# Graph attention with its running maximum kept from group to group, and the first loads of three later stages issued earlier

## What was changed

In **attention**, three things. The table of maxima is gone: the maximum of the group before (`mnew` of the neighbouring buffer) is carried on, and `reset`, which is minus a very large number where a group begins a new bin and 0 elsewhere, is added first. `reset` is made once, ahead of the steps, with one matmul (`fresh`) and four small VectorE instructions. The maximum's high half and the maximum itself are now two equal instructions that don't wait for each other. The high half of the scores is rounded by ScalarE. And the three compute engines do the parts of a step in a new order.

```diff
-                    v.tensor_copy(at[0], e[s1][:, :, :]).then_inc(high, 1)
+                    nc.scalar.activation(spread_at(s1, 0), e[s1][:, :, :], ACT.Copy).then_inc(high, 1)
...
+                def running_maximum(out, done):
+                    v.scalar_tensor_tensor(out=out, in0=mnew[s3][:, :], scalar=reset[:, bass.ds(g2, 1)], in1=tmax[:, :],
+                                           op0=ALU.add, op1=ALU.max).then_inc(done, 1)
...
-                    v.tensor_tensor(mnew[:, :], tmax[:, :], m, ALU.max).then_inc(mnew_ready, 1)
-                    dve.wait_ge(mnew_ready, g2 + 1)
                     wait_positive(dve, me_ready, g2)
-                    v.tensor_copy(mparts[:, 0, :], mnew[:, :]).then_inc(m_high, 1)
+                    running_maximum(mparts[:, 0, :], m_high)
+                    running_maximum(mnew[s2][:, :], mnew_ready)
                     dve.wait_ge(m_high, g2 + 1)
...
-                    v.tensor_tensor(drop[:, :], m, mnew[:, :], ALU.subtract).then_inc(drop_ready, 1)
-                    dve.wait_ge(drop_ready, g2 + 1)
-                    v.tensor_scalar(m, mnew[:, :], 0.0, None, ALU.add).then_inc(m_kept, 1)
+                    v.scalar_tensor_tensor(out=drop[:, :], in0=mnew[s3][:, :], scalar=reset[:, bass.ds(g2, 1)], in1=mnew[s2][:, :],
+                                           op0=ALU.add, op1=ALU.subtract).then_inc(drop_ready, 1)
```

The two CASTs, the TENSOR_SCALAR and the load of the bin's number are gone; the score `e` is now the last work before `tmax`. Further up in VectorE's step the products of tiles 0 and 1 (`f`) moved ahead of `z`, the first instruction that needs the newest gather. On TensorE the four transposes into `pT` moved from the head of a step to behind the sums of tiles 0 and 1:

```diff
-                if 0 in parts:
-                    pe.wait_ge(away_ready, t + 1)
-                    wait_positive(pe, ohT_ready, t)
-                    for k in range(K):
-                        ins = nc.tensor.transpose(pT[:, k * P:(k + 1) * P], away[u][:, k, :], c["identb"][:, :])
-                    ins.then_inc(turned, 1)
                 if 3 in parts:
                     wait_positive(pe, acc_done, g)
                     sums(g, range(ON_DVE))
                 if 0 in parts:
                     bin0 = bin_of(pe, t)
+                    pe.wait_ge(away_ready, t + 1)
+                    wait_positive(pe, ohT_ready, t)
+                    for k in range(K):
+                        ins = nc.tensor.transpose(pT[:, k * P:(k + 1) * P], away[u][:, k, :], c["identb"][:, :])
+                    ins.then_inc(turned, 1)
```

In the **mixture** the 12 loads move from the stage's start into the layer norm two stages earlier, behind that stage's own two loads:

```diff
             def _(sp):
                 load_gate(sp)
+                if ahead is not None:
+                    ahead(sp)
...
-                    layer_norm(nc, "ln1", c, x_res, xnT, side=side1(1), gate=gate)
+                    layer_norm(nc, "ln1", c, x_res, xnT, side=side1(1), gate=gate, ahead=m.load)
```

More of the change, by code:

```diff
@@ L317, in of, with layer_norm @@
         return self.logits[:, t * self.experts:(t + 1) * self.experts]
-def layer_norm(nc, name, c, x_res, xnT, table=None, add=False, side=None, fill=None, gate=None, stats=None, between=None):
+def layer_norm(nc, name, c, x_res, xnT, table=None, add=False, side=None, fill=None, gate=None, stats=None, between=None, ahead=None):
     SL, BEHIND = 5, 2
@@ L1115, in _ @@
         def _(pe):
-            pe.wait_ge(ready, 12)
+            pe.wait_ge(fresh_ready, 2)
+            nc.tensor.matmul(psum[:, 0:GROUPS], c["ones"][0:1, 0:P], fresh[:, :], start=True, stop=True).then_inc(fresh_spread, 1)
+            pe.wait_ge(ready, 13)
             def step(t, i, u, parts):
@@ L1799, in routed, with load @@
         token = S.sb("token", [P, NT], I32)
+        two = range(2)
+        w1 = [S.sb(f"w1{u}", [P, 2, HID]) for u in two]
+        w2 = [S.sb(f"w2{u}", [P, 2, HID]) for u in two]
+        w3 = [S.sb(f"w3{u}", [P, HID // P, D]) for u in two]
+        w_s = [[S.sem(f"w{n}_loaded{u}") for n in range(3)] for u in two]
+        v1 = a["L1_ffn_w1"].rearrange("e (k p) n -> e p k n", p=P)
+        v2 = a["L1_ffn_w2"].rearrange("e (k p) n -> e p k n", p=P)
+        v3 = a["L1_ffn_w3"].rearrange("e (k p) n -> e p k n", p=P)
+        def load(sp, dest, view, e, sem):
+            sp.dma_start(dest[:, :, :], view[bass.ds(e, 1)].rearrange("o p k n -> (o p) k n")).then_inc(sem, 16)
         with Stage(nc, "pick") as s:
@@ L1845, in routed, with _ @@
             block = s.block()
+            @block.sync
+            def _(sp):
+                for u in two:
+                    e = sp.value_load(expert[0:1, u:u + 1], min_val=0, max_val=EX1 - 1)
+                    for n, (w, view) in enumerate(((w1, v1), (w2, v2), (w3, v3))):
+                        load(sp, w[u], view, e, w_s[u][n])
             @block.tensor
@@ L1898, in routed @@
             p3 = [s.ps(f"p3{u}", [P, D]) for u in two]
-            w_s = [[s.sem(f"w{n}_loaded{u}") for n in range(3)] for u in two]
             got_s = [s.sem(f"got_s{u}") for u in two]
```

188 lines of the change are left out of this document (101 added, 87 removed).

## The computation

```python
x = x + _L0_gnn_ref(_layernorm(x), conv_weights, attn_l, attn_r, h_bias, src, dst, edge_type_8)
x = x + _L0_ffn_ref(_layernorm(x)[None], sW1, ..., eW1, ..., gW, gb)[0]
x = x + _L1_gnn_ref(_layernorm(x), edge_attr_20, Wf1, bf1, Wf2, bf2, Wu1, ..., gamma, beta, edge_index)
x = x + _L1_ffn_ref(_layernorm(x)[None], gate_w, gate_b, w1, w2, w3)[0]
```

```python
el = jnp.sum(feat_src_e * attn_l[edge_type], axis=-1)
er = jnp.sum(feat_dst_e * attn_r[edge_type], axis=-1)
e = jax.nn.leaky_relu(el + er, negative_slope=0.2)
m = jax.ops.segment_max(e, edge_dst, num_segments=N_NODES)
ex = jnp.exp(e - m[edge_dst])
h = segment_sum(ex / denom[edge_dst] * feat_src_e, edge_dst)
```

## The kernel as it stood

| | |
|---|---|
| median of 3 runs | 3579.28 us (3573.96 to 3586.25) |
| the profiled execution | 3581.9 us, span of its trace 3580.2 us |
| busy, of the span | PE 82%, POOL 60%, DVE 59%, PEld 58%, ACT 39% |
| attention, first gather to last sum | 581.8 to 1695.6 us |
| mixture | 1785.8 to 2007.2 us |
| layer norm after it, with POOL's sends | 2007.9 to 2084.2 us |
| convolution | 2091.2 to 2899.6 us |
| the last stage (experts) | 3099.2 to 3556.8 us |

### Its profile

The page is one execution under the profiler, slowest core; times in us unless marked ns, Lnnn a source line. Parts: engine busy times, 40 slices in busy tenths (PEclk is TensorE's granted clock), DMA queues, the critical chain, the costliest instruction groups (busy, mean ns, idle before and its releaser), DMA issues. The chain is left out here.

```text
span 3580.2 us, 65835 instructions
## 1 busy us (share of the span) xinstructions
PE 2937.3 (82%) x16592; PEld 2071.6 (58%) x16593; DVE 2129.1 (59%) x5052; ACT 1385.3 (39%) x3859; POOL 2135.9 (60%) x2086
## 2 busy tenths in 40 slices
PE   5399893888888888887389529999999987599996
PEld 1288651444444444444355327877787865488886
DVE  8511455877787788777533428888888845511110
ACT  1223103777677777776123213333333323022221
POOL 3677674777777777775477556666666610144442
PEclk8599995998999899898599669999999996799998
DMA  4444201233333333354000132323232321366564
GB/s 119 129 134 143 73 2 50 76 74 74 74 74 74 74 75 75 73 75 53 14 18 10 51 111 84 86 84 86 84 86 84 85 27 45 106 170 185 136 160 109
DMA packets 196221, 299.33 MB, mean 84 GB/s; under 512 B 55052, under 2 KB 141877, under 8 KB 195446
## 3 DMA queue, kind: packets, MB, share of 16 engines
q0 software_dynamic: 92864, 169.84, 21.7%
q1 hardware_dynamic: 103286, 128.71, 11.0%
HBM read 231.14 MB, written 71.03 MB: 84 GB/s over the span
## 5 line engine op out<-in xcount | busy, mean ns | idle before, releaser
L954 POOL DMA_INDIRECT att_got<-feat,att_rowidx x588 | 598.5, 1018 | 225.7 <-issue 166.6
L1501 POOL DMA_INDIRECT conv_got<-xtab,conv_rowidx x500 | 489.8, 980 | 294.2 <-DVE conv_msg L1608 163.1
L300 POOL DMA_INDIRECT table<-l0a_rec,l0a_addr x357 | 366.6, 1027 | 179.5 <-issue 109.0
L1553 PE MATMUL conv_pf<-conv_wf,conv_act 128*128 128x256 f32 x2000 | 453.6, 380 | 0.0
L1125 PE MATMUL att_psum<-att_f,att_onehot 128*128 128x260 f32 x1176 | 378.8, 451 | 66.7 <-DVE l_acc L1023 66.4
L1553 PEld LDWEIGHTS conv_pf<-conv_wf,conv_act 128*128 128x128 f32 x2000 | 380.4, 190 | 64.9 <-issue 0.3
L1030 DVE TENSOR_REDUCE att_tmax<-att_pmax 128x4 f32<-128x2048 f32 x147 | 336.2, 2287 | 39.4 <-PE att_pmax L1176 39.3
L1519 ACT ACTIVATE conv_act<-conv_p,conv_bf 128x512 f32<-128x512 f32 x250 | 158.4, 684 | 508.5 <-PE conv_p L1545 508.5
L300 POOL DMA_INDIRECT table<-recs_rec,recs_addr x255 | 247.6, 971 | 158.8 <-issue 78.1
L1066 ACT ACTIVATE att_f<-att_got,att_ex 128x64 f32<-128x64 f32 x1176 | 310.8, 336 | 1.4 <-issue 1.0
L2001 PE MATMUL moe_p<-moe_xT,moe_w 128*128 128x128 f32 x2368 | 283.5, 277 | 24.5 <-DMA moe_w<-in_L_ffn_w 11.5
(11 more groups left out here) (378 smaller groups left out, 5064.9 us busy)
## 6 DMA issues: line engine op xcount, KB each, us to landing
moe_w<-in_L_ffn_w SPq DMA_DIRECT2D x96, 512.0 KB, 5.8
feat<-proj_out SPq DMA_DIRECT2D x30, 1040.0 KB
att_got<-feat,att_rowidx POOLq DMA_INDIRECT x588
conv_got<-xtab,conv_rowidx POOLq DMA_INDIRECT x500, 2.8
xtab<-ln_row SPq DMA_DIRECT2D x60, 128.0 KB, 1.7
table<-recs_rec,recs_addr POOLq DMA_INDIRECT x469, 2.1
table<-l0a_empty SPq DMA_DIRECT2D x25, 240.0 KB
conv_recs<-table SPq DMA_DIRECT2D x1, 6000.0 KB
```

Source lines behind the costliest of these rows:

```text
L300: self.nc.gpsimd.indirect_dma_start(out=self.table, out_offset=bass.IndirectOffsetOnAxis(ap=self.addrs[:, j:j + 1], axis=0), in_=self.recs ...
L954: nc.gpsimd.indirect_dma_start(out=got[u][:, k, :], out_offset=None, in_=feat, in_offset=bass.IndirectOffsetOnAxis(ap=rowidx[:, g * K + k: ...
L1501: nc.gpsimd.indirect_dma_start(out=got[g % 3][:, k, :], out_offset=None, in_=xtab, in_offset=bass.IndirectOffsetOnAxis(ap=rowidx[:, g * K ...
L1553: ins = nc.tensor.matmul(pf[b][:, k, :], act1[s3][:, h, (2 * b + k) * P:(2 * b + k + 1) * P], wf2[:, h, :], start=(h == 0), stop=(h == 1))
```

## Measured

Change in run time: -0.68%.

The changed kernel takes **3550.7 us** (median of 20 runs) against 3576.5 for the kernel before beside it (20 runs): a ratio of **0.9932, 95% interval 0.9914 to 0.9949**, so it is faster by about 24 us. The forecast was 42.6 us less, 3537 us in a range of 3514 to 3559. One run of the changed kernel, of 3601.6 us at a mean granted clock of 0.872, counts as disturbed and is left out of the ratio. The others lie far apart, from 3533.0 to 3574.4 us, and the time follows TensorE's mean granted clock: 0.907 in the shortest of them, 0.887 in the longest. The runs of the kernel before lie between 3567.8 and 3586.3.

What follows compares the result with a forecast made beforehand. POOL was taken to pace attention at 7.42 us a group; 16.4 (attention) + 9.4 (mixture) + 13.3 (convolution) + 3.5 (experts) = 42.6 us less gave 3537 us, range 3514 to 3559.

Steps and rivals of the forecast that it cites:

- POOL paces attention; a shorter step is hidden: Attention: POOL needs 7.42 us a group, the compute step 6.69, so 0.2 to 0.3 us off the step counts nothing.
- Attention, -16.4: Attention: earlier products on ScalarE return POOL's buffers sooner, 12 us in short waits and 4.4 at the start; bounds 0 and 20.1.
- Attention gains nothing: Rival, attention: POOL's waits come back elsewhere or its issues collide more with VectorE; 3553 us, chance 0.15.
- Slower: the transposes to `pT`: Rival, attention: transposes behind sums waiting for `acc` lengthen the step to 7.76 us, over POOL's pace; 3603 us, chance 0.04.
- POOL is freed by the missing CASTs: Rival, attention: three VectorE instructions fewer in each of 147 steps take 67 us off POOL's path; 3470 us, chance 0.03.
- Mixture, -9.4: Mixture's start: with weights already loaded, TensorE starts some 0.2 us after the barrier, 9.4 us gained; bounds 8 and 9.6.
- Convolution, -13.3: Convolution's start: `wf1` alone on its semaphore lets TensorE start 16.0 us earlier, less two costs; net 13.3, from 8 to 16.
- The late load: Convolution: the large load, 11136 of 12000 columns, is issued last and takes 17 us with the DMA engines to itself.
- the row numbers: Convolution, step 5: making the other 464 of 500 row numbers there costs 0.7 us.
- Experts, -3.5: Experts' start: with no weights in flight the second gather lands after 2.8 us, 3.5 us gained; bounds 0 and 5.5.
- Waits for `att_f` near 10: Sign, attention: POOL's waits for `att_f` fall from 29.4 us to near 10, almost all of it the issue gap.
- VectorE's waits for `att_got` grow: Sign, attention: VectorE's waits for gathers to land, 85.0 us in 65 waits before, get longer.

Runs made afterwards that it cites:

- attention alone: The kernel before with only `attend` of the change, against the kernel before: 3574.2 us, ratio 1.0001 (0.9977 to 1.0025).
- the loads alone: The changed kernel with `attend` put back as it was, so only the early loads remain, against the kernel before: 3549.7 us, ratio 0.9934.
- turn_first: The changed kernel with TensorE's four transposes into `pT` back at the head of a step, against the kernel before: 3527.0 us, ratio 0.9871; again 3526.7, 0.9844.

## Review

### Why the prediction was right, and where its reasons were not

The time lies in the range and faster was given 0.92, but the sum of 42.6 us came to 24, and the largest term failed. The range held because it took in the rival in which attention gains nothing, and that is what the time shows, for another reason than the rival's: in part this is luck.

- **POOL paces attention; a shorter step is hidden.** True at full clock. The step of 6.69 was read from a full-clock row alone, and every comparison with 7.42 was made with it. 225 of attention's 1130 us lay at half clock in the kernel before, and a step that lies wholly there takes 9.49 us. That is **the step that failed**: it left out that there are two steps, one on either side of POOL's pace, and so did not ask what the new order makes of the longer one (10.13 us, in stretches of up to 71.6).
- **Attention, -16.4.** The median shows 0 (attention alone 1.0001), with 3552 to 3601 in single runs; the profile's -19.4 is one end of such a spread. With the transposes back attention gains 22.7 us, but by two mechanisms, of which the forecast had one. POOL's standing still for the products falls from 20.1 us to 3.3, as the forecast said (though the same attention in the loads alone has 24 waits of 18.4 us together, so 11.2 of standing still). POOL's issues, which the forecast put at nothing, fall from 827.0 to 814.3 us. By the times of the kernels with one part put back, the products' place is worth 9 to 13 us and the CASTs 8 to 11; whether the two simply add up was not tested.
- **"Attention gains nothing", 3553.** By its number this rival came true; by its reason (collisions of POOL's issues with VectorE) it did not.
- **"Slower: the transposes to `pT`".** The mechanism was named, with its price, and given 0.04 on the ground that TensorE has a little to spare and the chains get shorter. At full clock that held: 6.49. Alone in the kernel before it costs 100 us and more, and in the changed kernel it took all of attention's gain.
- **"POOL is freed by the missing CASTs", 3470.** It was set aside with one gather that had a CAST inside and was short. The kernel without CASTs but with the same work shows that they do cost, 8 to 11 us, not 67. The 88 us of this rival also count one instruction too many: the maximum's high half is still an instruction, though no longer a CAST, so VectorE sheds two for each group and not three (2367 in attention before, 2077 with the change). The Trainium skill, SBUF — State Buffer, section "SBUF: two separate sides", has the rule: such a copy of VectorE and GpSimd shut each other out. The runs agree with its direction in attention, and the CAST of 4.40 us beside the MEMSET shows it plainly; held for their whole length the CASTs would have cost up to 73 us, and these runs show 8 to 11.
- **Mixture, -9.4.** 7.2; the bounds were 8 to 9.6. The 0.2 us after the barrier is the mis-sized part: POOL's MEMSET of 1.37 us was next in line, so TensorE started 8.1 us earlier, and the table of waits named only the last releaser. The other 0.9 us lies behind TensorE's start, where the same code takes from 211.1 to 216.5 us in the profiles.
- **Convolution, -13.3.** The late load (17.1 us for 17), the row numbers (0.72 for 0.7) and the wait (1.0 for 2) were right. TensorE's start came 12.8 us earlier, not 16.0, because of the held CAST. The other 4 of the stage's 17.0 us lie behind TensorE's start and are not explained: the time at half clock there is the same (10.0 us before, 9.2 after), and other executions differ by as much, with stages of 799.7 to 808.4 us in the three profiles with the old loads and 787.0 to 792.5 in the eleven with the new.
- **Experts, -3.5.** The start moved by 3.3 us; its effect on the end is not settled, as the late tiles of single executions are larger.
- **What would show it.** Waits for `att_f` near 10: no, 20.7, and 6.6 with the transposes back. A mean gather near 1018: no, 1003, then 994. VectorE's waits for `att_got` grow: no, they shrink to 54.7. That is not POOL delivering sooner, since in turn_first, where it does, they are about 74; VectorE is later itself, at the score terms (84.2 us, 56.1 in turn_first). The mixture's first matmul within 0.5 us of the barrier: no, 1.5. The convolution's first transposes after 11 us: no, 14.15. The experts' matmuls after about 4: 4.6.

**What stays open**: why the clock stays low for 30 to 72 us at a time, at least once in each profile, when TensorE's transposes stand behind the sums, and for at most 17, behind the stretch at the start, when they don't; that it does is shown, by the profiles of four kernels with the one order and ten with the other. It is also open which of the edits shortens POOL's standing still apart from the products' 5.5 us, and at which moment of a gather's issue a CAST delays it: a CAST inside a gather can cost nothing, as in the earlier trace rows.

### What to carry to other kernels

Read the length of a step at each clock that the trace shows, and compare each with the pace of the engine that is taken for the bound: an order can be free at full clock and set the end at half clock. A kernel whose runs spread with the granted clock must be judged by its median over many runs, since its best profile can show a gain that the middle does not have. When the last wait of a start is taken away, look for the next one on every engine, POOL's clearing of a tile too, and check that the stage's end moves with its start: 4.2 us of an earlier start in the convolution moved its end by 1.

### What was not expected of the hardware

- A CAST of VectorE from SBUF to SBUF that starts 2.24 us into a MEMSET of POOL took 4.40 us instead of 0.28; in the nine profiles that have it there it took 4.22 to 4.49 and ended 0.14 us after the MEMSET. A TENSOR_TENSOR in the same place took its usual 0.41.
- TensorE stayed at 1.2 GHz for 51.2 and 71.6 us while its records show it busy in every microsecond of them. The Trainium skill, TensorE: Matmul & The Clock Gate, section "HAM oscillation — how this bites in real kernels", puts a falling clock down to long waits between bursts of matmuls; here the fall came behind a wait of 1.89 us, and the low clock outlasted it by five steps without a pause in TensorE's records.
